# Six steps of the merged front moved, the first quad's keys and queries loaded apart, and heads stored batch by batch for the reshuffle

### What is the reference?

```python
# layer 1: selective state-space scan
xn = layernorm(layernorm(x)) * gamma + beta
xb, z = split(xn @ W_in)
x_act = silu(conv3(xb) + conv_b)
delta = softplus(x_act @ W_xp @ W_dt + b_dt)
Bm, Cm = x_act @ W_Bg @ W_Bp, x_act @ W_Cg @ W_Cp
h = scan(exp(delta * A), delta * Bm * x_act)
x = x + ((Cm * h + x_act * D_skip) * silu(z)) @ W_out + layernorm(x)
# layer 2: attention over the context
q, k, v = heads(layernorm(x) @ w_q + b_q), heads(ctx @ w_k + b_k), heads(ctx @ w_v + b_v)
attn = softmax(q @ k.T / sqrt(8)) @ v              # (batch, head, token, 8)
attn = attn.reshape(B, -1, 128)                    # no transpose: rows mix heads and tokens
x = x + attn @ w_0 + b_0 + ...
```

### Which lines change?

Six places in the front: ScalarE does the first norm's squares ahead of the weight ordering and first context copy; TensorE does the `w_up` product ahead of batch 2's value products; VectorE's split of batch 3 goes behind `delta`; ScalarE's logarithm goes ahead of batch 3's keys; TensorE's output product goes ahead of batch 6's key products; the transposes of `hq` and the copy of `hT` go ahead of batch 7's values. The first quad's keys, zeros and values are loaded while batch 6 is in work, its queries alone after the queries are stored. In the heads, GpSimd adds the bias batch by batch, and each batch is stored while the next runs; the last batch is stored in two parts (12 heads, then 4), and the gather is in two (14 tiles, then 2). The output stage works by rows 0 to 8, 8 to 12, 12 to 16.

```diff
 # front, sync
+                if b == B - 2:
+                    sp.wait_ge(high_ready, 3)
+                    sp.wait_ge(value_taken, 2 * G + 1)
+                    sp.wait_ge(quads.cleared, 2 * QUADS + 1)
+                    quads.load_keys(sp, 0, 0)
...
+            sp.wait_ge(q_stored, 3 * 16)
+            quads.load_queries(sp, 0, 0)
             for k in range(2):
                 sp.wait_ge(v_stored[k], 16 * B // 2)
             for k in range(PARTS_HELD):
                 sp.wait_ge(k_stored[k], 3 * 16 * B // PARTS_HELD)
-            sp.wait_ge(q_stored, 3 * 16)
-            sp.wait_ge(quads.cleared, 2 * QUADS + 1)
-            quads.load(sp, 0, 0)
 # front, vector
             dve.tensor_scalar(v[:, :], chain, b_dt, None, ALU.add).then_inc(v_ready, 1)
-            split(3)
             dve.wait_ge(e_ready, 1)
...
             dve.wait_ge(delta_ready, 1)
+            split(3)
 # front, scalar
+            norm_scalar(act, tiles(h0), tiles(sq), st, steps, 1)
+            copy_context(0)
             act.wait_ge(kv_loaded, KV_LOADS * 16)
             order_weights(act, wk, wk_raw, wk_ordered)
-            copy_context(0)
-            norm_scalar(act, tiles(h0), tiles(sq), st, steps, 1)
...
+            act.wait_ge(e_ready, 1)
+            act.activation(u[:, :], e[:, :], ACT.Ln, bias=1.0).then_inc(log_ready, 1)
             take_keys(3)
             round_keys(3)
-            act.wait_ge(e_ready, 1)
-            act.activation(u[:, :], e[:, :], ACT.Ln, bias=1.0).then_inc(log_ready, 1)
...
-            take_values(7)
             act.wait_ge(hq_transposed, 1)
             act.activation(hT[:, :], chain, ACT.Copy).then_inc(hqT_ready, 1)
+            take_values(7)
 # front, tensor
-            value_products(2)
             pe.wait_ge(low_ready, 1)
             product(0, w_up[0:64, :], low[0:64, :]).then_inc(v_product, 1)
+            value_products(2)
...
-                key_products(b)
                 if b == 6:
                     pe.wait_ge(gated_ready, 1)
...
                     last.then_inc(out_product, 1)
+                key_products(b)
...
-            value_products(7)
             pe.wait_ge(hq_ready, 1)
             transpose_tokens(g, pe, tiles(hq), 0, hq_transposed)
+            value_products(7)
 # heads, gpsimd
+            def add_bias(b, cols):
+                pool.tensor_tensor(shuffle.heads_out[:, 2 * b:2 * b + 2, cols], shuffle.heads_out[:, 2 * b:2 * b + 2, cols],
+                                   shuffle.bv_rows[:, cols].unsqueeze(1).to_broadcast([P, 2, cols.stop - cols.start]),
+                                   ALU.add).then_inc(shuffle.biased, 1)
+            for b in range(BATCHES - 1):
+                pool.wait_ge(mix_divided, (b + 1) * QUADS)
+                add_bias(b, slice(0, P))
+            pool.wait_ge(mix_divided, QN - 1)
+            add_bias(BATCHES - 1, slice(0, (HEADS - 4) * dh))
+            pool.wait_ge(mix_divided, QN)
+            add_bias(BATCHES - 1, slice((HEADS - 4) * dh, P))
 # heads, sync
                 quads.load(sp, b, j)
+                if j == QUADS - 1 and not (isinstance(b, int) and b == 0):
+                    sp.wait_ge(shuffle.biased, b)
+                    shuffle.store(sp, b - 1, slice(0, HEADS), shuffle.spread)
+            shuffle.load(sp)
             walk(sp, stream)
+            sp.wait_ge(shuffle.biased, BATCHES)
+            shuffle.store(sp, BATCHES - 1, slice(0, HEADS - 4), shuffle.last_spread)
+            sp.wait_ge(shuffle.spread, 16 * 2 * (BATCHES - 1))
+            shuffle.gather(sp, slice(0, TILES - 2), shuffle.gathered)
+            sp.wait_ge(shuffle.biased, BATCHES + 1)
+            shuffle.store(sp, BATCHES - 1, slice(HEADS - 4, HEADS), shuffle.last_spread)
 # output, sync
-            for b in range(BATCHES):
-                for q in range(2):
-                    sp.dma_start(shuffle[b, :, q].rearrange("h p e -> p h e"),
-                                 heads_out[:, 2 * b + q, :].rearrange("p (h e) -> p h e", e=dh)).then_inc(spread, 16)
-            sp.wait_ge(spread, 16 * TILES)
-            sp.dma_start(rows[:, :, :], shuffle.rearrange("b h q p e -> (b h q p e)").rearrange("(t p c) -> p t c", p=P, c=P))\
-                .then_inc(gathered, 16)
+            sp.wait_ge(shuffle.last_spread, 16 * 2 * 2)
+            shuffle.gather(sp, slice(early, TILES), shuffle.last_gathered)
```

More of the change, by code:

```diff
@@ L778, in narrow_cross_stage, with __init__, load, store @@
         front(nc, g, d, name, qd, kd, vd, dh, scale, quads)
-        heads_out = so.sb("heads_out", [P, TILES, P])
-        narrow_heads(nc, g, name, quads, heads_out, dh)
-        reshuffled_output(nc, g, name, heads_out, d[name + "_w_0"], d[name + "_b_v"], dh)
+        shuffle = Shuffle(nc, so, name, d[name + "_w_0"], d[name + "_b_v"], dh)
+        narrow_heads(nc, g, name, quads, shuffle, dh)
+        reshuffled_output(nc, g, name, shuffle)
+class Shuffle:
+    def __init__(self, nc, s, name, wo, bv, dh):
+        self.memory = nc.dram_tensor(name + "_shuffle", (BATCHES, HEADS, 2, P, dh), F32, kind="Internal").ap()
+        self.dh, self.wo, self.bv = dh, wo, bv
+        self.heads_out = s.sb("heads_out", [P, TILES, P])
+        self.rows = s.sb("rows", [P, TILES, P])
+        self.wo_sb = s.sb("out_wo", [P, P])
+        self.bv_rows = s.sb("bv_rows", [P, P])
+        self.w_loaded, self.biased = s.sem("out_w_loaded"), s.sem("biased")
+        self.spread, self.gathered = s.sem("spread"), s.sem("gathered")
+        self.last_gathered, self.last_spread = s.sem("last_gathered"), s.sem("last_spread")
+    def load(self, sp):
+        sp.dma_start(self.bv_rows[:, :], self.bv.partition_broadcast(P)).then_inc(self.w_loaded, 16)
+        sp.dma_start(self.wo_sb[:, :], self.wo).then_inc(self.w_loaded, 16)
+    def store(self, sp, b, heads, done):
+        c = slice(heads.start * self.dh, heads.stop * self.dh)
+        for q in range(2):
+            sp.dma_start(self.memory[bass.ds(b, 1), heads, q].rearrange("b h p e -> p (b h) e"),
+                         self.heads_out[:, bass.ds(2 * b + q, 1), c].rearrange("p t (h e) -> p (t h) e", e=self.dh))\
+                .then_inc(done, 16)
+    def gather(self, sp, tiles, done):
+        flat = self.memory.rearrange("b h q p e -> (b h q p e)").rearrange("(t p c) -> p t c", p=P, c=P)
+        sp.dma_start(self.rows[:, tiles, :], flat[:, tiles, :]).then_inc(done, 16)
 class ContextRing:
@@ L817, in load, with load_queries, load_keys @@
     def load(self, sp, b, j):
+        self.load_keys(sp, b, j)
+        self.load_queries(sp, b, j)
+    def load_queries(self, sp, b, j):
+        for i in range(2):
+            row = 64 * i + SHIFT_ROWS
+            for part, copies in ((0, 3), (1, 2), (2, 1)):
+                sp.dma_start(self.qstack[j][row:row + copies * self.dh, i, :, :], self.qd[0:copies, j, i, bass.ds(b, 1)])\
+                    .then_inc(self.loaded[j], 16)
+                row += copies * self.dh
+    def load_keys(self, sp, b, j):
         done = self.loaded[j]
@@ L829, in load @@
                              .to_broadcast([copies, 1, self.dh, 2 * KEYS])).then_inc(done, 16)
-                sp.dma_start(self.qstack[j][rows, i, :, :], self.qd[0:copies, j, i, bass.ds(b, 1)]).then_inc(done, 16)
                 row += copies * self.dh
@@ L1265, with narrow_heads @@
 PARTS_HELD = 2
-def narrow_heads(nc, g, name, quads, heads_out, dh):
+def narrow_heads(nc, g, name, quads, shuffle, dh):
     with ExitStack() as ctx:
@@ L1303, in narrow_heads @@
         STEPS = 2 * KT
-        out_f = heads_out[:, :, :].rearrange("p t c -> p (t c)")
+        out_f = shuffle.heads_out[:, :, :].rearrange("p t c -> p (t c)")
         block = ctx.enter_context(nc.Block())
@@ L1330, in _ @@
                 pool.memset(lows[i][:, :, :], 0.0).then_inc(lows_cleared, 1)
+            pool.wait_ge(shuffle.w_loaded, 32)
+            def add_bias(b, cols):
[9 more added lines that the diff above has]
+            add_bias(BATCHES - 1, slice((HEADS - 4) * dh, P))
         @block.sync
@@ L1564, in _, with reshuffled_output @@
             divide(QN - 1, BATCHES - 1, QUADS - 1)
-def reshuffled_output(nc, g, name, heads_out, wo, bv, dh):
-    shuffle = nc.dram_tensor(name + "_shuffle", (BATCHES, HEADS, 2, P, dh), F32, kind="Internal").ap()
+def reshuffled_output(nc, g, name, shuffle):
     with ExitStack() as ctx:
         s = Stage(nc, ctx, g.sems, name + "_out")
-        rows = s.sb("rows", [P, TILES, P])
         rowsT = s.sb("rowsT", [P, TILES * P])
[L1574 to L1577, removed]
         rows_transposed, rowsT_ready, product_done = s.sem("rows_transposed"), s.sem("rowsT_ready"), s.sem("product_done")
+        early = TILES - 2
         block = ctx.enter_context(nc.Block())
@@ L1582, in _ @@
         def _(sp):
-            sp.dma_start(bv_rows[:, :], bv.partition_broadcast(P)).then_inc(w_loaded, 16)
-            sp.dma_start(wo_sb[:, :], wo).then_inc(w_loaded, 16)
-            sp.wait_ge(biased, 1)
-            for b in range(BATCHES):
```

(43 more changed lines are left out.)

### Where does the old version spend its time?

The page is one execution under the profiler, slowest core; times in us unless marked ns, Lnnn a source line. Parts: engine busy times, 40 slices in busy tenths (PEclk is TensorE's granted clock), DMA queues, the critical chain, the costliest instruction groups (busy, mean ns, idle before and its releaser), DMA issues. The chain is left out here.

```text
span 3509.1 us, 64346 instructions
## 1 busy us (share of the span) xinstructions
PE 3081.4 (88%) x20932; PEld 2315.5 (66%) x20932; DVE 2376.5 (68%) x4295; ACT 1986.6 (57%) x4279; POOL 445.8 (13%) x560
## 2 busy tenths in 40 slices
PE   7589999996388878884699999999999999999995
PEld 4323333332255435543699999999989999999995
DVE  5788888884266646653377777777767777777774
ACT  6347776675266546642266565655656656565553
POOL 3100000000133123300111010101101111010100
PEclk8789999998588979996699999999999999999997
DMA  5421111113200000000100000000000000000000
GB/s 172 146 58 49 48 50 47 45 52 14 31 1 0 7 16 1 0 7 27 29 1 0 10 0 10 1 0 10 0 11 0 0 10 0 1 0 0 1 0 15
DMA packets 149031, 76.42 MB, mean 22 GB/s; under 512 B 101026, under 2 KB 139580, under 8 KB 148860
## 3 DMA queue, kind: packets, MB, share of 16 engines
q1 hardware_dynamic: 148860, 74.36, 8.4%
HBM read 52.77 MB, written 21.17 MB: 21 GB/s over the span
## 5 line engine op out<-in xcount | busy, mean ns | idle before, releaser
L687 DVE TENSOR_TENSOR L_xattn_heads_plo<-banks,L_xattn_heads_phi 128x512 fp32r<-128x512 f32 (+1 forms) x1024 | 555.0, 584 | 324.1 <-ACT L_xattn_heads_phi L624 323.9
L624 ACT ACTIVATE L_xattn_heads_phi<-banks 128x512 fp32r<-128x512 f32 (+1 forms) x1024 | 470.3, 519 | 280.7 <-PE banks L518 280.4
L1484 DVE TENSOR_REDUCE L_xattn_heads_peaks<-banks 128x1 f32<-128x802 f32 x512 | 493.1, 988 | 100.8 <-PE banks L1351 96.8
L700 DVE TENSOR_REDUCE L_xattn_heads_peak<-banks 128x1 f32<-128x1024 f32 (+1 forms) x512 | 482.7, 982 | 105.5 <-PE banks L500 105.1
L1465 ACT ACTIVATE L_xattn_heads_probsT<-banks 128x512 f32<-128x512 f32 (+1 forms) x832 | 433.7, 600 | 180.3 <-PE banks L1400 175.5
L543 PE MATMUL banks<-L_xattn_heads_phi,L_xattn_heads_khi 128*128 128x256 f32 (+1 forms) x1664 | 509.0, 306 | 0.0
L648 ACT ACTIVATE L_xattn_heads_probs<-banks,L_xattn_heads_shift 128x1024 f32<-128x1024 f32 (+1 forms) x512 | 472.4, 936 | 35.4 <-DVE L_xattn_heads_shift L708 34.6
L518 PE MATMUL banks<-ident,L_xattn_heads_probs 128*128 128x128 f32 (+1 forms) x3328 | 475.7, 275 | 2.8 <-DVE L_xattn_heads_plo L687 2.8
L545 PE MATMUL banks<-L_xattn_heads_phi,L_xattn_heads_klo 128*128 128x256 f32 (+1 forms) x1664 | 468.3, 281 | 0.0
L544 PE MATMUL banks<-L_xattn_heads_plo,L_xattn_heads_khi 128*128 128x256 f32 (+1 forms) x1664 | 467.9, 281 | 0.0
L498 PE MATMUL banks<-L_xattn_heads_chi,L_xattn_heads_qhi 128*128 128x512 f32 (+1 forms) x1024 | 367.4, 359 | 19.9 <-DVE L_xattn_heads_clo L693 11.3
(11 more groups left out here) (364 smaller groups left out, 4658.6 us busy)
## 6 DMA issues: line engine op xcount, KB each, us to landing
L_xattn_keys<-front_parts SPq DMA_DIRECT2D x24, 400.2 KB, 4.7
L_xattn_kstack<-L_xattn_keys SPq DMA_DIRECT2D x64, 150.1 KB
L_xattn_values<-front_values SPq DMA_DIRECT2D x8, 936.0 KB, 3.7
L_xattn_values<-L_xattn_values SPq DMA_DIRECT2D x32, 234.0 KB
L_xattn_kstack<-L_xattn_keys SPq DMA_DIRECT2D x64, 100.1 KB
front_raw<-in_ctx_dram SPq DMA_DIRECT2D x8, 768.0 KB
L_xattn_heads_raw<-in_ctx_dram SPq DMA_DIRECT2D x8, 768.0 KB
L_xattn_kstack<-L_xattn_keys SPq DMA_DIRECT2D x64, 50.0 KB
```

Source lines behind the costliest of these rows:

```text
L624: act.activation(turned_into(phi, k, q, j), turned_group(turned[j], j), ACT.Copy)\
L687: dve.tensor_tensor(turned_into(plo, k, q, j), turned_group(turned[j], j), turned_into(phi, k, q, j), ALU.subtract).then_inc(plo_ready, 1)
L700: ins = dve.tensor_reduce(peak[:, q, i:i + 1], score[:, c0:c1], AX.X, ALU.max)
L1484: dve.tensor_reduce(peaks[parity][:, 2 * q + i, c % 2:c % 2 + 1], half[c % 2][:, :, 0:WINDOW_KEYS], AX.XY, ALU.max).then_inc(chunk_taken, 1)
```

### How fast was the old version?

| what | us |
|---|---|
| median of 3 runs | 3510.68 |
| profiled execution: its own time / its span | 3510.78 / 3509.1 |
| busy: PE / DVE / ACT / POOL | 3081.4 / 2376.5 / 1986.6 / 445.8 |
| mean granted TensorE clock, stretch 0 to 88 / 88 to 176 / 264 to 352 us | 0.88 / 0.76 / 1.00 |
| scan's gated product ready / queries split done (front) | 122.0 / 162.5 |
| last load of the first quad issued | 175.5 |
| last quad's heads divided (end of the heads) | 853.4 |
| 16 stores of heads issued; gather issued | 858.8 to 880.5; 884.7 |
| next layer's first vector operation | 910.1 |

### Faster or slower?

Change in run time: -1.6%.

The changed kernel took 3452.11 us (median of 4 runs, 3440.16 to 3455.2) against 3507.22 us for the kernel before (median of 4, 3502.01 to 3511.58): ratio 0.9837, 95% interval 0.982 to 0.9854, so 55 us faster.

The account below looks back on a forecast made before the run. The prediction took the heads as TensorE-bound and unchanged, with savings where no engine is full: front 11, first loads 9 and tail 39 us, together 59 us off, giving 3452 us in a range of 3441 to 3466 us.

Parts of the forecast that it names:

- front term: Front, ahead of the first loads: reordered steps on VectorE, ScalarE and TensorE save about 11 us.
- The tail: Last division of the heads to end of residual add: 51 us falls to about 12, saving about 39 us.
- The heads keep their pace: Heads: bound by TensorE, so they should keep their pace, with no time saved or lost.
- The strongest rival: Heads: 32-byte batchwise stores make TensorE wait 10 us in each of seven batches, ending at 3522 us; given little chance.
- The first loads: First load issue to first product: 15.7 us for 15 transfers becomes about 6.5 with six query loads, saving about 9.
- about 2.8 us saved: Front, first norm: VectorE no longer waits 2.86 us for ScalarE's squares, which now come first.
- the w_up product ahead of batch 2's value products: Front: value products 2 follow the w_up product, so ScalarE copies batch 3's context later, costing 2 us.
- VectorE's series: Front, split 3 behind delta: the series starts when the exponential is there, saving some 6 us.
- Its comparison: Front, VectorE's series: 6.3 us of the 7.52 us comparison read as a wait for GpSimd, to be saved.
- Split 3 in the chain: Front: VectorE's split of batch 3 now lies inside the chain, costing 2.8 us.
- a held cast: Front: a cast held by GpSimd, costing 1 us.
- The output product: Front: it gains 3 us, but ScalarE then comes late to the third norm by about as much.

### Why the prediction held, and where its front term missed

The forecast was 3452 us in a range of 3441 to 3466, and 3452.11 was measured. The main cause of the 55 us is the stretch behind the heads: from the last division to the next layer's first operation 57.0 us before, 16.8 after. With that part of the change alone the kernel took 3467.2 us, against 3509.9 beside it.

**The tail, forecast 39 us: 40.2 measured.** Two mechanisms make it. Before, 16 stores took 21.65 us of the queue, with nothing else running; with seven of eight batches stored during the heads, but the last batch and everything behind it in one piece, the stretch was 31.7 us, so what is done early is worth 25.3. Some 20 of these are the stores; 4.9 come from bias rows and weights that are loaded at the start of the heads and from a bias add on one batch instead of all, which the forecast did not tell apart. Splitting the last batch, the gather and the output stage is worth the other 14.9. The forecast had put two stores and their landing, a gather of two tiles and four tiles of arithmetic at 12 us from the last division to the end of the residual add; it took 10.9 (836.32 to 847.18). One piece of that picture is off: the late gather is not what ends last. It was issued at 839.11 and landed 2.1 us later, but TensorE took the last four tiles at 844.01, because it was at work on the twelve early tiles, which it could begin only at 838.12, behind the barrier at the end of the heads.

**The heads keep their pace: right.** 671.4 us from first product to last division against 671.5, and 671.9 with the tail alone. The strongest rival, 10 us of waiting per batch behind the stores of 32-byte pieces, did not come: the queue issued each store in 0.48 us (median of 18, the longest 2.16), and TensorE reached the end of the heads no later for it. The forecast had put a pair of stores at 3 us of a batch of 80; by the median it is 1.

**The first loads, forecast 9 us: 10.4 measured.** With all loads at the end of the front again the first product came 19.6 us behind the last query split instead of 8.75. The mechanism is as forecast: six query loads are left between the last query store and the first product. They took 5.5 us from their first issue to the product, 3.84 of it issue, where 6.5 were forecast; behind nine other loads their issue had taken 8.45.

**The front, forecast 11 us: 6.3 measured.** This is the step that failed, and it failed in two terms. (Its terms, added up, give 9 to 10 us and not 11.) First, "about 2.8 us saved" by doing the first norm's squares first: VectorE's wait of 2.86 us went from the first norm to the second (2.94 us), because ScalarE now ordered the weights and copied the context later, TensorE's key products began at 17.34 instead of 13.11 and ran 5.12 us, and ScalarE came to the second squares late. With that order alone put back, the work behind the second norm started at 31.20 against 31.34, no difference. Second, the w_up product ahead of batch 2's value products: this move was forecast at 2 us and cost 4.4 in the profiled run, as ScalarE began the Abs, its next step of the chain, at 72.89 instead of 68.48: it takes these values and copies batch 3's context first. The product waits for a copy on ScalarE that the value products had covered; with TensorE idle for 1.97 us ahead of it, it took 7.01 us at a granted clock of 0.52, instead of 3.70 at 1.00 (0.50 is the lower level, 1.2 GHz, and 1.00 the upper, 2.4). With only this order undone the last query split came 4.6 us earlier than in the changed kernel. So about 2 us of the cost are the order, as forecast, and the rest is the clock, which the forecast had left out: in the kernel with the first norm's order put back the product waited for the same 1.97 us, yet took 3.70 us, the Abs began at 70.3, and the last query split came 2.2 us earlier. By the start of the Abs the cost was 2 to 7 us in four traces; what sets the clock there stays open. In these traces the step only costs, though the timed runs, which spread over 15 us, cannot show it.

The other terms of the front came in near their sizes. VectorE's series starts when the exponential is there, 6.3 us of waiting less (6 forecast). Its comparison took 1.23 us instead of 7.52 (6.3 forecast): VectorE had waited for GpSimd, which ran a subtraction and two memsets without a break; with the memsets alone moved away, in the kernel before, the comparison took 3.93 us and again ended 1.07 us behind GpSimd. The Trainium skill (SBUF — State Buffer, "Who interferes with whom") says that VectorE in a two-port mode and GpSimd exclude each other for a whole instruction; the trace agrees, with 7.52 against 1.23 us, and shows besides that the wait lasted over three GpSimd instructions in a row. Split 3 in the chain cost 2.8, as forecast. The 1 us that was forecast for a held cast fell on another operation: the product with xa took 3.02 us instead of 2.29, beside GpSimd's subtraction, while the cast took 0.99. The same section of the Trainium skill says that a VectorE instruction with two SBUF inputs contends with a GpSimd instruction that reads SBUF; that fits the 3.02 us, as the product overlapped the subtraction for 0.87 us and came out 0.73 longer. The output product gained 2.7 us and the third norm's squares came 1.8 us late (3 and 3 forecast). Batch 7's order (at most 1 forecast) changed nothing that shows: from the end of the third norm to the last query split it is 21.1 us in both kernels.

That the total was met within a microsecond is partly luck: 59 us were forecast to come off 3510.68; the profiled spans differ by 56.9, the front 5 us under its term, tail and loads 1.2 and 1.4 over, and the medians by 55, with the kernel before at 3507.22 by its four runs. Run to run the changed kernel moves by 15 us.

### What carries over to other kernels?

Look at what a queue does between two engine-bound stages: 16 stores and a gather that nothing hid stood in a stretch of 57 us, which fell to 16.8 when each batch was stored as soon as it was ready and only the last quad's share was left behind the barrier; the same goes for weights that the next stage needs. A swap that removes a wait on one engine should be followed to the next wait of the same kind: here the 2.9 us simply moved one norm on. And before moving a product up, check that its input is already there; work put ahead of it that seems to delay it may be what covers the wait and keeps TensorE busy.

### What did the runs show of the hardware?

- One VectorE operation (tensor_scalar, 128x2048, f32 in, int32 out) took 1.23 us beside an idle GpSimd, 3.93 us beside one GpSimd instruction and 7.52 us beside three in a row; in both cases it ended 1.07 to 1.08 us behind the last of them. It did not get in between the three.
- The granted clock of TensorE in the same code differs from run to run: the w_up product behind an idle gap of 1.97 us took 7.01, 7.17 and 4.96 us in three kernels that are the same up to there (granted 0.52 in the first), and 3.70 us (granted 1.00) in a fourth, with another order on ScalarE in the first norm.
- The same six query loads took the SyncE queue 3.84 us to issue alone and 8.45 us behind nine other loads.
- Code that is the same in all kernels (all layers behind the context attention) took 2593.2 to 2601.6 us in eight traces. In the one of 2593.2 the first 200 us of it were granted 0.84, in the kernel before, with 2599.0, 0.81. Differences of single runs under about 10 us say nothing here; the events of the trace do.
